# First batch of two attention stages made inside the expert stage before them, and a per-tile ring for the expert weights

**Trace summary.** The page is one execution under the profiler, slowest core; times in us unless marked ns, Lnnn a source line. Parts: engine busy times, 40 slices in busy tenths (PEclk is TensorE's granted clock), DMA queues, the critical chain, the costliest instruction groups (busy, mean ns, idle before and its releaser), DMA issues. The chain is left out here.

```text
span 4556.5 us, 69961 instructions
## 1 busy us (share of the span) xinstructions
PE 3855.5 (85%) x24474; PEld 1543.7 (34%) x24474; DVE 3092.8 (68%) x4838; ACT 2747.3 (60%) x4403; POOL 1580.4 (35%) x1117
## 2 busy tenths in 40 slices
PE   5677877777969999997999958888888788999997
PEld 0122222224424444443444422222222234444443
DVE  6899999995646664554555558877788366666664
ACT  7999999994235553225222226666777556666664
POOL 7999999992022310000000001122110033333331
PEclk9999999997979999998999979999999689999999
DMA  1222233333232314321433310111110132222221
GB/s 67 44 43 39 52 59 59 59 59 65 66 61 43 57 22 114 102 64 57 142 98 103 93 37 24 24 24 25 35 31 6 55 74 68 70 68 70 70 71 38
DMA packets 225119, 268.86 MB, mean 59 GB/s; under 512 B 94952, under 2 KB 134248, under 8 KB 223984
## 3 DMA queue, kind: packets, MB, share of 16 engines
q1 hardware_dynamic: 223792, 263.32, 24.7%
q10 hardware_dynamic: 960, 0.79, 0.1%
HBM read 164.63 MB, written 36.45 MB: 44 GB/s over the span
## 5 line engine op out<-in xcount | busy, mean ns | idle before, releaser
L1604 POOL TENSOR_TENSOR a_dmg<-a_d_pad 128x1856 f32<-128x1856 f32 (+3 forms) x256 | 1002.8, 3970 | 37.1 <-PE PS L1711 21.9
L1281 ACT ACTIVATE a_probs<-PS 128x512 f32<-128x512 f32 x1024 | 538.3, 603 | 298.6 <-PE PS L1110 298.4
L1330 DVE TENSOR_REDUCE a_mx<-PS 128x2 f32<-128x1024 f32 x512 | 603.0, 1220 | 127.6 <-PE PS L1097 119.1
L1913 DVE SCALAR_TENSOR_TENSOR a_bond<-a_a_pad,a_pos,PS 128x512 f32<-128x512 f32 (+3 forms) x1024 | 665.6, 715 | 0.3 <-PE PS L1711 0.3
L321 ACT ACTIVATE m_silu<-PS 128x512 f32<-128x512 f32 x344 | 205.4, 597 | 634.0 <-PE PS L251 634.0
L1793 ACT ACTIVATE a_dmg<-a_dmg,w_a 128x1856 f32<-128x1856 f32 (+3 forms) x256 | 489.6, 1912 | 3.6 <-POOL a_dmg L1604 3.5
L1785 ACT ACTIVATE a_bond<-a_bond 128x1856 f32<-128x1856 f32 (+3 forms) x256 | 466.7, 1823 | 27.3 <-DVE a_bond L1913 26.2
L412 DVE TENSOR_TENSOR m_prod<-m_silu,PS 128x512 f32<-128x512 f32 x344 | 236.5, 687 | 313.4 <-PE PS L255 311.7
L1711 PE MATMUL PS<-a_bond,w_a 128*32 128x480 f32 (+3 forms) x2048 | 286.5, 633 | 124.4 <-ACT a_bond L1785 110.7
L1711 PE MATMUL PS<-a_dmg,w_a 128*32 128x480 f32 (+3 forms) x2048 | 279.0, 618 | 130.9 <-ACT a_dmg L1793 130.4
L251 PE MATMUL PS<-X,w_m 128*128 128x512 f32 x688 | 354.8, 597 | 0.0
(11 more groups left out here) (290 smaller groups left out, 6317.4 us busy)
## 6 DMA issues: line engine op xcount, KB each, us to landing
f_swap<-f_crossed SPq DMA_DIRECT2D x512, 64.0 KB, 2.0
m_spread<-scratch SPq DMA_DIRECT2D x152, 192.0 KB, 3.0
m_spread<-scratch SPq DMA_DIRECT2D x208, 128.0 KB, 3.0
scratch<-a_probs SPq DMA_DIRECT2D x64, 256.0 KB, 11.1
f_v_even<-f_v SPq DMA_DIRECT2D x128, 128.0 KB, 2.3
strip_scratch<-a_parts SPq DMA_DIRECT2D x96, 128.0 KB, 2.3
m_spread<-scratch SPq DMA_DIRECT2D x48, 256.0 KB, 5.0
m_spread<-scratch SPq DMA_DIRECT2D x144, 64.0 KB, 2.9
```

What stands on the lines that cost most here:

```text
L1281: act.activation(probs[:, step % RING, j, :], PS[:, 4 + v % 3, :], ACT.Exp)\
L1330: dve.tensor_reduce(mx[:, g % 2, tt, 2 * pr:2 * pr + 2], PS[:, bank:bank + 2, :], AX, ALU.max, negate=True).then_inc(maxed.sem, 1)
L1604: return pool.tensor_tensor(dmg[:, n % RING, :, t0:], later, own, ALU.subtract)
L1913: m = dve.scalar_tensor_tensor(bond[:, n % RING, c, t0:], a_pad[:, g, d + t0:d + T], pos[:, d:d + 1], PS[:, OWN + g, t0:], ALU.add, ALU.su ...
```

**Timings so far.**

| what | us |
|---|---|
| median of three runs (lowest, highest) | 4555.06 (4546.22, 4557.76) |
| profiled execution, its own time / its span | 4558.24 / 4556.5 |
| TensorE busy over the span | 3855.5 (85%) |
| VectorE / ScalarE / GpSimd busy | 3092.8 / 2747.3 / 1580.4 |
| a1 start: GpSimd clears a_q_str, a_neg_max, a_v_aug | 6.92, 0.95, 3.52 |
| a3 start: GpSimd clears a_q_str, a_neg_max, a_v_aug | 7.03, 0.95, 1.80 |
| one step of the split of batch 0 in a1, VectorE (four of them) | 1.23 |
| one step of the split of batch 1 in a1, GpSimd (four of them) | 1.89 to 2.12 |
| VectorE busy in 1143 to 1253 us (m0) | 67.59 of 110.00 |

**Reference program.**

```python
x = _layernorm(x + _L0_ffn_ref(x, ...))   # 8 experts, top 2, one shared     "m0"
x = _layernorm(x + _L1_attn_ref(x, ...))  # causal attention, 16 heads       "a1"
x = _layernorm(x + _L1_ffn_ref(x, ...))   # 8 experts, top 2, one shared     "m1"
...
x = _layernorm(x + _L2_ffn_ref(x, ...))   # 32 experts, top 4                "m2"
x = _layernorm(x + _L3_attn_ref(x, ...))  # differential attention, rotary   "a3"

# an expert stage: every expert is computed for every token, then weighted
h = silu(gate) * up                       # per expert and token
out = einsum('te,ted->td', rw, einsum('tef,efd->ted', h, Wd))
# an attention stage
logits = einsum('bhqd,bhkd->bhqk', q, k) * scale; attn = softmax(logits)
```

**Patch.** Two objects, `Ahead1` for a1 and `Ahead3` for a3, hold the tiles and semaphores of the attention's first steps while the expert stage before it runs (m0 for a1, m2 for a3). Inside that expert stage, from batch 3 of m0 and batch 6 of m2 on, they add one step behind each tile: the layernorm of batch 0, its projections, rotation (a3), split, and at the end of SyncE's program the write and read of the strips. GpSimd clears the strips in 12 pieces, each after another tile. The layernorm block behind m0 and m2 starts at batch 1, and the attention stage no longer does any of this for batch 0. In a1 the split of batch 1 on GpSimd is cut in two, with the first maximum of batch 0 between. The weights of a1 and a3 are loaded one stage earlier, behind those of m0 and m2. In all three expert stages `m_spread` becomes a ring of 10, 13 and 12 tiles, waited for tile by tile. A tile that no weight is read for is multiplied by a tile of ones.

```diff
+    def pool(self, pool, hid_ready, per_batch):           # class Ahead
+        pieces = [(q, n, 4) for n in range(0, 16, 4)] + [(k, n, 2) for n in range(0, 16, 2)]
+        for g, (tile, first, count) in enumerate(pieces):
+            pool.wait_ge(hid_ready.sem, hid_ready.at(g // per_batch, g % per_batch + 1))
...
+    def norm_tensor(self, pe, step, out_kept, rows_kept):
+        if step == 0:
...
+            pe.matmul(bank, self.C["inv_d"], self.Y[:, 0, :], start=True, stop=True).then_inc(self.mean_ready.sem, 1)
+        if step == 3:
...
+            pe.matmul(bank, self.C["inv_d"], self.X[:, 0, :], start=True, stop=True).then_inc(self.var_ready.sem, 1)
+    def norm_scalar(self, act, step):
+        if step == 2:
...
+            act.activation(self.X[:, 0, :], self.Y[:, 0, :], ACT.Square).then_inc(self.squared.sem, 1)
+        if step == 4:
...
+            act.activation(self.rstd[:, :], self.PS[:, self.banks[0], :], ACT.Ln, bias=self.C["eps"])\
+               .then_inc(self.log_ready.sem, 1)
+            act.wait_ge(self.log_ready.sem, self.log_ready.at(0, 1))
+            act.activation(self.rstd[:, :], self.rstd[:, :], ACT.Exp, scale=-0.5).then_inc(self.rstd_ready.sem, 1)
...
+        if step == 8:                                       # Ahead1.tensor; Ahead3 has q, q_sw, then k, k_sw
+            pe.matmul(bank, self.W["q"], self.X[:, 0, :], start=True, stop=True).then_inc(self.q_ready.sem, 1)
+        if step == 10:
+            pe.matmul(bank, self.W["k"], self.X[:, 0, :], start=True, stop=True).then_inc(self.qk_ready.sem, 1)
...
+        if 12 <= step <= 15:                                # Ahead1.vector
+            self.split(dve, 0, step - 12)
+    def sync(self, sp):
+        sp.wait_ge(self.parts_ready.sem, self.parts_ready.at(0, 1))
+        self.write_parts(sp, 0)
+        sp.wait_ge(self.strips_set.sem, 13)
+        sp.wait_ge(self.parts_out.sem, self.parts_out.at(0, 96))
+        self.read_strips(sp, 0)
...
-        spread = s.sb(f"{tag}_spread", [P, ring, NT, T])    # moe
+        spread = s.sb(f"{tag}_spread", [P, ring, T])
+        plain = s.sb(f"{tag}_plain", [P, T])
...
+                    if g >= ring and pieces(f):
+                        sp.wait_ge(hid_ready.sem, hid_ready.at((g - ring) // NT, (g - ring) % NT + 1))
...
+                    if ahead:
+                        ahead.tensor(pe, b * NT + f - ahead.at * NT, out_kept, rows_kept)
...
-            project(0)                                      # attn1, TensorE
             project(1)
-            pe.wait_ge(set_up, 4)
-            pe.wait_ge(strips_set, 5)
...
-            project(0, 0)                                   # attn3, TensorE
-            project(0, 1)
-            pe.wait_ge(set_up, 4)
+            pe.wait_ge(set_up, 3)
             pe.wait_ge(out_scaled, 1)
...
+        made_ahead = {"m0": ("a1", Ahead1, 3), "m2": ("a3", Ahead3, 6)}
...
-            "m2": lambda w: moe(nc, "m2", X, Y, PS, C, w, "sigmoid_top", 32, 4, [96] * 32, [1, 2, 4, 5, 6, 6], 1, scratch),
+            "m2": lambda w: moe(nc, "m2", X, Y, PS, C, w, "sigmoid_top", 32, 4, [96] * 32, 12, scratch, ahead["a3"]),
...
+            if name in made_ahead and following:
+                views = later_views
+                layernorm(nc, f"ln{n}", X, Y, PS, C, (), 1)
```

More of the change, by code:

```diff
@@ L65, in sig, with layernorm @@
         return Signals(self.sem(name), per, ahead)
-def layernorm(nc, tag, X, Y, PS, C, following):
+def layernorm(nc, tag, X, Y, PS, C, following, first=0):
     with ExitStack() as ctx:
@@ L82, in layernorm @@
         block = ctx.enter_context(nc.Block())
+        count = NB - first
         @block.sync
         def _(sp):
-            if following:
-                C["load"](sp, following)
+            for name in following:
+                C["load"](sp, name)
         @block.tensor
@@ L92, in mean @@
             def mean(b):
-                pe.matmul(PS[:, b, :], C["inv_d"], Y[:, b, :], start=True, stop=True).then_inc(mean_ready, 1)
+                pe.matmul(PS[:, b, :], C["inv_d"], Y[:, first + b, :], start=True, stop=True).then_inc(mean_ready, 1)
             def variance(b):
                 pe.wait_ge(squared, b + 1)
-                pe.matmul(PS[:, b, :], C["inv_d"], X[:, b, :], start=True, stop=True).then_inc(var_ready, 1)
+                pe.matmul(PS[:, b, :], C["inv_d"], X[:, first + b, :], start=True, stop=True).then_inc(var_ready, 1)
             for b in range(LEAD):
                 mean(b)
-            for b in range(LEAD, NB):
+            for b in range(LEAD, count):
                 mean(b)
                 variance(b - LEAD)
-            for b in range(NB - LEAD, NB):
+            for b in range(count - LEAD, count):
                 variance(b)
@@ L111, in scale @@
                 dve.wait_ge(rstd_ready, b + 1)
-                dve.tensor_tensor(X[:, b, :], Y[:, b, :], rstd[:, b % RING, :], ALU.mult).then_inc(scaled, 1)
-            for b in range(NB):
+                dve.tensor_tensor(X[:, first + b, :], Y[:, first + b, :], rstd[:, b % RING, :], ALU.mult).then_inc(scaled, 1)
+            for b in range(count):
                 dve.wait_ge(mean_ready, b + 1)
-                dve.tensor_tensor(Y[:, b, :], Y[:, b, :], PS[:, b, :], ALU.subtract).then_inc(centred, 1)
+                dve.tensor_tensor(Y[:, first + b, :], Y[:, first + b, :], PS[:, b, :], ALU.subtract).then_inc(centred, 1)
                 if b >= LEAD:
                     scale(b - LEAD)
-            for b in range(NB - LEAD, NB):
+            for b in range(count - LEAD, count):
                 scale(b)
@@ L132, in inverse @@
                 act.activation(rstd[:, b % RING, :], rstd[:, b % RING, :], ACT.Exp, scale=-0.5).then_inc(rstd_ready, 1)
-            for b in range(NB):
+            for b in range(count):
                 act.wait_ge(centred, b + 1)
-                act.activation(X[:, b, :], Y[:, b, :], ACT.Square).then_inc(squared, 1)
+                act.activation(X[:, first + b, :], Y[:, first + b, :], ACT.Square).then_inc(squared, 1)
                 if b >= LAG:
                     inverse(b - LAG)
-            for b in range(NB - LAG, NB):
+            for b in range(count - LAG, count):
@@ new lines, with __init__, tensor, scalar @@
+class Ahead1(Ahead):
+    BLOCKS = ((0, 3), (3, 2), (5, 1))
+    def __init__(self, *args):
+        super().__init__(*args)
+        self.qk_ready = self.sig("qk_ready", 1)
+        self.q_ready = self.sig("q_ready", 1)
+        self.q_kept = self.sig("q_kept", 1)
+        self.k_kept = self.sig("k_kept", 1)
+        self.loaded = [self.sig(f"loaded{i}", 12 * 16) for i in range(2)]
+    def tensor(self, pe, step, out_kept, rows_kept):
+        self.norm_tensor(pe, step, out_kept, rows_kept)
+        bank = self.PS[:, self.banks[1], :]
+        if step == 8:
+            pe.wait_ge(self.scaled.sem, self.scaled.at(0, 1))
+            pe.wait_ge(rows_kept.sem, rows_kept.at(self.at + 1, 1))
+            pe.matmul(bank, self.W["q"], self.X[:, 0, :], start=True, stop=True).then_inc(self.q_ready.sem, 1)
+        if step == 10:
+            pe.wait_ge(self.q_kept.sem, self.q_kept.at(0, 1))
+            pe.matmul(bank, self.W["k"], self.X[:, 0, :], start=True, stop=True).then_inc(self.qk_ready.sem, 1)
+        if step == 12:
+            pe.wait_ge(self.k_kept.sem, self.k_kept.at(0, 1))
+    def scalar(self, act, step):
+        self.norm_scalar(act, step)
+        if step == 11:
+            act.wait_ge(self.qk_ready.sem, self.qk_ready.at(0, 1))
+            act.activation(self.qk[:, 1, :], self.PS[:, self.banks[1], :], ACT.Copy).then_inc(self.k_kept.sem, 1)
+    def vector(self, dve, step):
+        self.norm_vector(dve, step)
+        if step == 9:
+            dve.wait_ge(self.q_ready.sem, self.q_ready.at(0, 1))
+            dve.tensor_scalar(self.qk[:, 0, :], self.PS[:, self.banks[1], :], 8.0 ** -0.5, None, ALU.mult)\
+               .then_inc(self.q_kept.sem, 1)
+        if 12 <= step <= 15:
+            self.split(dve, 0, step - 12)
+    def split(self, eng, b, step):
+        def part(i):
+            return self.parts[:, :, :, :].rearrange("p n i t -> p i n t")[:, i, :, :]
+        qk = self.qk[:, :, :]
+        if step == 0:
+            eng.wait_ge(self.q_kept.sem, self.q_kept.at(b, 1))
+            eng.wait_ge(self.k_kept.sem, self.k_kept.at(b, 1))
+            eng.wait_ge(self.strips_set.sem, 1)
+            if b > 0:
+                eng.wait_ge(self.parts_out.sem, self.parts_out.at(b - 1, 96))
+            eng.tensor_tensor(part(0), qk, self.nil[:, :, :].to_broadcast([P, 2, T]), ALU.add)\
+               .then_inc(self.split_step.sem, 1)
+        if step == 1:
+            eng.wait_ge(self.split_step.sem, self.split_step.at(b, 1))
+            eng.tensor_tensor(qk, qk, part(0), ALU.subtract).then_inc(self.split_step.sem, 1)
+        if step == 2:
+            eng.wait_ge(self.split_step.sem, self.split_step.at(b, 2))
+            eng.tensor_tensor(part(1), qk, self.nil[:, :, :].to_broadcast([P, 2, T]), ALU.add)\
```

(176 more changed lines are left out.)

194 lines of the change are left out of this document (96 added, 98 removed).

**After the run.** Run time went down by 1.1%.

The changed kernel took 4501.69 us, median of three runs (4499.75 to 4509.97), against 4555.06 us before: a ratio of 0.9885, with a 95% interval of 0.9854 to 0.9916. The kernel became 53.4 us, or 1.2%, faster. The profiled execution took 4501.69 us, its span 4499.8 us (before 4556.5 us).

A forecast was written before the change was run, and what follows sets the result against it. The prediction saw TensorE standing still at the starts of a1 and a3 and full in m0 and m2. Gains of 73 us less costs of 15 us gave net 58 us: 4498 us, range 4485 to 4516 us.

The forecast's parts named there:

- The main cause: Start of a1 and a3: without the uncovered chain, first scores come 35.5 us earlier in a1, some 34 us in a3.
- What is left in a3: Before a3's first scores: GpSimd's clearing of two smaller tiles remains, about 3.5 us behind 2678.72.
- The cost in the full TensorE: m0 and m2: four and six matmuls added to a full TensorE, 10 times 0.86 or 8.6 us.
- 2 us of stall in each stage: m0 and m2: ScalarE's function changes and VectorE's splits, with about 40% slack, cost 4 us in all.
- The layernorms: The two layernorms each lose one batch, two matmuls of 0.86 us: 1.7 us less each.
- The ring: Expert stages: the ring alone should change nothing, as TensorE and not the transfers ends the tiles.
- The feared side: m1 and m2: late rings cost VectorE 0.25 us on each of 304 tiles, 76 us, about 4573 us; slower: chance 0.02.
- Queueing: Earlier weight load and GpSimd's order at the start of a1: may take 2 to 3 us.
- The size: Whole kernel: 73 us of gain against 15 us of cost, net 58 us.
- change its function once and back: ScalarE in m0 and m2: one change for Ln and Exp and back per stage, within 2 us of stall each.

**Why the prediction was right.**

The prediction was 4498 us; 4501.69 us were measured, inside its range.

- **The main cause.** The first scores of a1 and of a3 waited for a chain that nothing covered: clearing, projection, split, write to DRAM, read back. The prediction put what can go at 35.5 us in a1 and about 34 us in a3. From the end of the layernorm to the first scores a1 now takes 7.27 in place of 42.72 us, a3 7.19 in place of 40.93 us: 35.5 and 33.7 us less. With only the write to DRAM and the read back put at the start of the two stages again, the first scores came 17.1 and 16.1 us later and the kernel took 4533.87 us. So the gain is that chain, in both stages, and half of it is the trip through DRAM. How the other half divides between clearing and split was not tested; in the trace of before, VectorE stood for 7.61 us in a1 and 3.77 us in a3 in front of the split until GpSimd's last clear was done.
- **What is left in a3.** The prediction let the scores wait for GpSimd's clearing of two small tiles. They do: the profile ends the 7.19 us before them with GpSimd's last clear of `a_v_aug`. Of these, 3.58 us is what TensorE waits at the entry of other stages too, so the clearing is worth some 3.6 us, as predicted. The scores do not read this tile; TensorE's program waits for it ahead of them.
- **The cost in the full TensorE.** Predicted were ten matmuls of 0.86 us, 8.6 us, and 2 us of stall in each stage. m0 grew by 5.8 us and m2 by 6.8 us. In m2 six matmuls at 0.86 us are 5.2 us, and one wait for ScalarE, which was loading function tables, is 1.4 us more, as the table of TensorE's waits in m2 shows (longest first: us in total, times, longest):

```profile
PE PS L539 <- PEq L72: 3.6, 1, 3.6
PE PS L521 <- ACT m_silu L593: 1.4, 1, 1.4
```

  (The first is the entry into the stage, which was there before.) In m0 four matmuls are 3.4 us, and the same table has 1.2 us of waits for VectorE:

```profile
PE PS L515 <- DVE m_wt L634: 0.7, 1, 0.7
PE PS L525 <- DVE m_prod L686: 0.5, 1, 0.5
```

  Both come from other engines by way of VectorE. A product of 0.19 us for `m_wt` took 1.45 us beside a clear on GpSimd, and the first VectorE product after ScalarE's table loads came 4.07 us late; the last section shows the lines. Neither wait is in the executions in which nothing was moved into m0. The rest of m0 is its end. TensorE stood for 2.50 us in front of the layernorm, 1.04 us before the change. SyncE was issuing the strips' reads until 1271.0 us, and all engines leave the block together at 1271.6 us. With the strips' write and read moved out of m0, the gap was 1.05 us again. The prediction had no term for this. SyncE's issues in the kernel after:

```profile
1259.63 4.99 SPq L301 DMA_DIRECT2D strip_scratch<-a_parts  x6
1266.44 2.23 SPq L312 DMA_DIRECT2D a_q_str<-strip_scratch  x6
1268.71 2.31 SPq L312 DMA_DIRECT2D a_k_str<-strip_scratch  x6
```

- **The layernorms.** 1.7 us less each was predicted. Behind m2 it is 12.89 in place of 14.63 us. Behind m0 nothing showed in the profiled execution, 14.57 against 14.64 us: its first four products took 5.37 us where four took 3.67 us before, and the granted clock over them was 0.68, against 1.00 before. They stood behind the 2.50 us gap. With a1 alone made ahead, the gap was 1.86 us, the four products took 3.67 us and this layernorm 12.89 us. So the batch was saved there too, and in this execution the lower clock took it back.
- **The ring.** Predicted as worth nothing: with only the rings changed the kernel took 4559.2 us against 4559.47 us, a ratio of 1.0011 (0.9994 to 1.0029). The feared side, VectorE waiting for its weights at every tile, did not come: over the whole kernel its wait for `m_spread` fell from 12.3 to 2.9 us. What the ring gives is room: in m2 the buffer holds 12 tiles in place of 24.
- **Queueing.** 2 to 3 us were set aside for the earlier weight load and for GpSimd's order in a1. From the start of the layernorm before m2 to m2's first gate matmul 33.71 us passed, 33.73 before: the load of a3's weights behind those of m2 costs nothing there. In a1 TensorE waited 0.84 us for GpSimd's first maxima; over all of a1 such waits add to 2.8 us, 2.0 us before.
- **The size.** Predicted were 73 us of gain and 15 us of cost, net 58 us (which gives 4497 us; the 4498 us are 1 us off the sum). In the stretches 71.0 us went and 12.5 us came, net 58.5 us. That the net agrees to half a microsecond is partly luck: both terms were some 2 us too large, and the spread of the executions is wider. The profiled spans give 56.7 us, and the 1.8 us between lie in the other stretches, above all a3's body, which took 4.7 us more than before. There two executions of one code differed by 10 us, with the granted clock at 0.97 against 0.84 in one 100 us window. The medians give 53.4 us; what takes the rest from them is not shown, and what decides the clock there stays open.

**What to carry to other kernels.**

Look at the seams: where stages are blocks of their own, the first batch's preparation stands uncovered, though the steady state hides it for every later batch; the wait in front of the first product of the stage is the price, and the preparation can go into the stage before it, if the engines that it needs have room there. What is moved costs what it takes on the engine that is full there (here 0.86 us a matmul), and on the others only what the full engine then waits for them (here 1.2 us in m0 and 1.4 us in m2). Its last transfers have to be issued well before the host stage ends, or the block's exit waits for the issuing engine (here 1.5 us in m0). Where the total of a kernel wanders by more than the parts under test, compare stretches between marks in the traces: here the way to the first scores, and m2, agreed within 0.02 us from kernel to kernel where medians were 12 us apart. Before moving work, look also at what its first step waits for: here the split stood behind a clear that it does not need.

**What the runs showed of the hardware.**

**Ln and Exp cost three table loads.** The prediction let ScalarE change its function once and back. ScalarE's timeline in m0 after the change shows a load before Ln, another before Exp, and a third before the next Silu:

```profile
1210.26 0.60 ACT L593 ACTIVATE m_silu<-PS 128x512 f32<-128x512 f32 x1 [1.15 <-PE PS L521]
1210.87 1.28 ACT L215 ACT_TABLE_LOAD   x1
1212.17 0.69 ACT L215 ACTIVATE a_rstd<-PS,w_const 128x512 f32<-128x512 f32 x1
1212.87 1.28 ACT L218 ACT_TABLE_LOAD   x1
1214.17 0.63 ACT L218 ACTIVATE a_rstd<-a_rstd 128x512 f32<-128x512 f32 x1
1214.82 1.28 ACT L593 ACT_TABLE_LOAD   x1
1216.11 1.08 ACT L593 ACTIVATE m_silu<-PS 128x512 f32<-128x512 f32 x2
```

ScalarE was away from the tiles from 1210.86 to 1216.11 us, 5.25 us, two tiles long. In m2 TensorE waited 1.4 us for it. In m0 it waited 0.46 us by way of VectorE, which stood for 4.07 us and then worked with hardly a gap up to the product that TensorE needed (VectorE, then TensorE):

```profile
1216.74 0.69 DVE L686 TENSOR_TENSOR m_prod<-m_silu,PS 128x512 f32<-128x512 f32 x1 [4.07 <-ACT m_silu L593]
...
1220.98 1.12 PE L525 MATMUL PS<-X,w_m 128*128 128x512 f32 x2 [0.46 <-DVE m_prod L686]
```

The Trainium skill (ScalarE: Activation LUTs, "Table sets: the hidden batching unit") says that one set holds both Ln and Exp and that one load does for the pair; where the loads are left to be placed automatically, as here, this trace has two. The layernorm blocks of this kernel, which name that set themselves, have one load each.

**A GpSimd operation with two inputs holds up VectorE's products of two on-chip tiles.** In m2 after the change, GpSimd's fill of a strip and VectorE beside it (each fence one engine's timeline):

```profile
2143.88 1.89 POOL L195 TENSOR_TENSOR a_k_str<-a_nil,w_a 128x1024 bf16<-128x1024 f32 x1
2146.39 1.89 POOL L195 TENSOR_TENSOR a_k_str<-a_nil,w_a 128x1024 bf16<-128x1024 f32 x1 [0.62 <-DVE m_hid L693]
```

```profile
2141.18 0.69 DVE L693 TENSOR_TENSOR m_hid<-m_prod,m_spread 128x512 f32<-128x512 f32 x1
...
2144.78 1.53 DVE L693 TENSOR_TENSOR m_hid<-m_prod,m_spread 128x512 f32<-128x512 f32 x1
2146.53 0.69 DVE L686 TENSOR_TENSOR m_prod<-m_silu,PS 128x512 f32<-128x512 f32 x1 [0.22 <-PE PS L525]
2147.36 1.48 DVE L693 TENSOR_TENSOR m_hid<-m_prod,m_spread 128x512 f32<-128x512 f32 x1
```

`m_hid`, whose inputs both lie in the on-chip memory, took 1.53 and 1.48 us in place of 0.69 and ended 0.5 us after GpSimd did, both times. `m_prod`, with one input from the matmul's accumulator, kept its 0.69 us beside the same GpSimd operation. Beside GpSimd's memset of 1.80 us, which started at 2141.93 us, an `m_hid` that started at 2142.60 us kept its 0.69 us too. This agrees with the Trainium skill (GPSIMD Engine Reference, "1. Specifications"), which says that GpSimd shares its memory interfaces with VectorE and collides with instructions that have two such inputs. In m2 it cost nothing, as VectorE had room between the tiles. In m0 it held a small product for the token weights, 0.19 us without such a neighbour, for 1.45 us, and TensorE waited 0.72 us for that one (GpSimd, VectorE, TensorE):

```profile
1191.74 1.89 POOL L195 TENSOR_TENSOR a_k_str<-a_nil,w_a 128x1024 bf16<-128x1024 f32 x1 [1.66 <-DVE m_hid L693]
...
1192.23 1.45 DVE L634 TENSOR_TENSOR m_wt<-m_wt,m_sums 128x32 f32<-128x32 f32 x1
...
1193.73 0.60 PE L515 MATMUL PS<-w_const,m_wt 128*8 128x128 f32 x4 [0.72 <-DVE m_wt L634]
```
